# Regrouping the second experts into five and three rows, starting the second attention two units earlier, and dividing its values instead of its weights

### What does this kernel compute?

```python
# second attention: over channels, one head
h = (xn - mean) / sqrt(var + 1e-5) * norm_w + norm_b
q, k, v = split(h @ qkv_w.T + qkv_b)            # read as (128 channels, 512) each
w = softmax(q @ k.T / sqrt(512), axis=-1)       # 128 x 128 a row
a = (w @ v) @ proj_w.T + proj_b + xn
# second experts: 8 experts, each token goes to 2 of them, 80 places an expert and row
buf[e, b, place] = xn[b, token]
y = relu(buf @ W1[e] + b1[e]) @ W2[e] + b2[e]   # 128 -> 512 -> 128
f[token] = sum of p * y[e, b, place] over the token's two picks
out = x + a * silu(f)
```

### What was edited?

The groups of batch rows are now five and three (`GROUPS_E`), so units 0 to 7 are 400 slots wide and units 8 to 15 are 240 wide. The base addresses follow, and the GpSimd gathers of rows 0 to 4 wait for units 0 to 7. Attention slots stand in the units from unit 6 on (`C_FROM`), so the tail has 30 slots. The tables for `take_z` and `gate` have other slots. `cwT` no longer waits for `weights`: it transposes the undivided exponentials, and ScalarE multiplies the applied values by the reciprocal sum as it takes them out of PSUM.

```diff
+GROUPS_E = (5, B - 5)
+GROUP_ROW = (0, GROUPS_E[0])
+GROUP_BASE = (0, E1 * CAP * GROUPS_E[0])
+WIDTH_E = tuple(CAP * n for n in GROUPS_E)
+WIDEST = max(WIDTH_E)
+def chunks_of(n):
+    w = WIDTH_E[n // E1]
+    return w // P, w % P
...
-        TAKE_Z = {16: 0, 24: 1, 32: 2, 36: 3, 44: 4, 52: 5, 60: 6, SLOTS_C: 7}
-        GATES = {18: 0, 26: 1, 34: 2, 38: 3, 46: 4, 54: 5, 62: 6, SLOTS_C + 1: 7}
+        TAKE_Z = {19: 0, 26: 1, 33: 2, 40: 3, 46: 4, 53: 5, 61: 6, SLOTS_C: 7}
+        GATES = {21: 0, 28: 1, 35: 2, 42: 3, 48: 4, 55: 5, 63: 6, SLOTS_C + 1: 7}
+        C_FROM = 6
...
-            sp.wait_ge(scattered.sem, scattered.at(B // 2, 0))
+            sp.wait_ge(scattered.sem, scattered.at(GROUPS_E[0], 0))
...
                 if name == "apply":
                     act.wait_ge(aT_ps.sem, r + 1)
-                    act.activation(aT[r % 2], c_bank(i), ACT.Copy).then_inc(aT_ready.sem, 1)
+                    act.wait_ge(csum_ready.sem, r + 1)
+                    act.activation(aT[r % 2], c_bank(i), ACT.Copy, scale=csum[:, r % 2:r % 2 + 1]).then_inc(aT_ready.sem, 1)
...
-                dve.reciprocal(csum[:, r % 2:r % 2 + 1], csum[:, r % 2:r % 2 + 1])
-                dve.drain()
-                dve.tensor_scalar(cw[:, r % 2, :], cw[:, r % 2, :], csum[:, r % 2:r % 2 + 1], None, ALU.mult
-                                  ).then_inc(cw_ready.sem, 1)
+                dve.reciprocal(csum[:, r % 2:r % 2 + 1], csum[:, r % 2:r % 2 + 1]).then_inc(csum_ready.sem, 1)
...
-                if n == E1 - 1:
-                    dve.wait_ge(xn1_kept.sem, xn1_kept.at(B, 0))
+                if n == C_FROM - 1:
                     hnorm(0)
...
                 if name == "cwT":
-                    pe.wait_ge(cw_ready.sem, r + 1)
+                    pe.wait_ge(cexp_done.sem, r + 1)
                     pe.transpose(out_[:, 0:C], cw[:, r % 2, :], ident[:, :]).then_inc(cwT_ps.sem, 1)
...
-                if n >= E1:
+                if n >= C_FROM:
                     c_slot(slot)
```

More of the change, by code:

```diff
@@ L62 @@
 PARTS = ((0, 0), (0, 1), (1, 0))
-assert C == P and NS * P == ROWS_E and E1 == B and TILES0 % NT == 0
+assert all(w > P and w % P for w in WIDTH_E) and C == P and NS * P == ROWS_E and E1 == B and TILES0 % NT == 0
 class Signal:
@@ L136, in build @@
         v2 = fb[:, 0:4096].rearrange("p (e m c) -> p e m c", e=E1, m=HM1)
-        xg = [fb[:, 5120 + 384 * i:5504 + 384 * i].rearrange("p (s c) -> p s c", c=C) for i in range(2)]
+        xg = [fb[:, 5120 + 512 * i:5632 + 512 * i].rearrange("p (s c) -> p s c", c=C) for i in range(2)]
         c2_b = fb[:, 4096:5120].rearrange("p (e c) -> p e c", e=E1)
@@ L240, in build @@
         xn0T = [xnT[:, :], facc[:, :, :].rearrange("p t c -> p (t c)")]
[L242 to L248, removed]
+        hid = [[a[:, m, 0:WIDEST] for a in pair for m in range(2)] for pair in ((h1, hu), (ht, hh))]
+        y_sb = [wv_flat[:, 512 * i:512 * (i + 1)].rearrange("p (s c) -> p s c", c=C) for i in range(2)]
+        hn = [xn, fb[:, 6144:6656].rearrange("p (t c) -> p t c", t=NT)]
         n_flat = n_all[:, :, :, :].rearrange("p a k c -> p (a k c)")
@@ L902, in _ @@
             for r in range(B):
[L903 removed]
+                if r in GROUP_ROW:
                     for half in range(2):
[L905 removed]
+                        pool.wait_ge(y_stored[half], 32 * (E1 // 2) * (group_of(r) + 1))
                 if r >= 3:
@@ L1200, in _ @@
             for n in range(UNITS_E):
-                slot = 4 * (n - E1)
+                slot = 4 * (n - C_FROM)
                 relu(n, 0)
@@ L1222, in _ @@
                     act.activation(xn_all[:, B - 1, :], flat(xn1), ACT.Copy).then_inc(xn1_kept.sem, 16)
-            for i in range(4 * E1, SLOTS_C):
+            for i in range(4 * (UNITS_E - C_FROM), SLOTS_C):
                 evacuate_c(i)
@@ L2089, in turned_in @@
                 pe.wait_ge(*(guard or (xT_low.sem, n)))
-                for s in range(3):
-                    w = P if s < 2 else HALF - 2 * P
+                k, left = chunks_of(n)
+                for s in range(k + 1):
+                    w = P if s < k else left
                     ins = pe.transpose(tr[:, s * P:s * P + w], xg[n % 2][0:w, s, :], ident[0:w, 0:w])
@@ L2100, in up, with down, down_chunk @@
                 for i, (w, x_) in enumerate(PARTS):
-                    ins = pe.matmul(bank(m)[:, 0:HALF], v1_hl(n % E1, w)[:, m * P:(m + 1) * P], xT_hl[n % 2][x_],
+                    ins = pe.matmul(bank(m)[:, 0:WIDTH_E[n // E1]], v1_hl(n % E1, w)[:, m * P:(m + 1) * P], xT_hl[n % 2][x_][:, 0:WIDTH_E[n // E1]],
                                     start=(i == 0), stop=(i == 2))
                 ins.then_inc(up_ps.sem, 1)
-            def down(n, s):
+            def down(n, i):
+                k, left = chunks_of(n)
+                for s in range(k + 1):
+                    if min(s, 2) == i:
+                        down_chunk(n, s, k, left)
+            def down_chunk(n, s, k, left):
                 if s == 0:
@@ L2163, in _ @@
             for n in range(UNITS_E):
-                slot = 4 * (n - E1)
+                slot = 4 * (n - C_FROM)
+                if n == C_FROM:
+                    pe.wait_ge(sa_read.sem, sa_read.at(B - 1, 1))
                 up(n, 0)
```

79 lines of the change are left out of this document (44 added, 35 removed).

### What does the profiler show before the change?

The page is one execution under the profiler, slowest core; times in us unless marked ns, Lnnn a source line. Parts: engine busy times, 40 slices in busy tenths (PEclk is TensorE's granted clock), DMA queues, the critical chain, the costliest instruction groups (busy, mean ns, idle before and its releaser), DMA issues.

```text
span 1441.2 us, 32467 instructions
## 1 busy us (share of the span) xinstructions
PE 1344.9 (93%) x10039; PEld 1187.9 (82%) x10039; DVE 1007.4 (70%) x3163; ACT 879.5 (61%) x2257; POOL 845.3 (59%) x1675
## 2 busy tenths in 40 slices
PE   5999998998999999999999999999999999899964
PEld 4548897887899899899889988998998899788842
DVE  7817774666778677677768767776877777545765
ACT  3546775445677677677667667776767777522321
POOL 6257884443776665756656575565557576633462
PEclk9999999999999999999999999999999999999997
DMA  7017002423300000000000000000000000012231
GB/s 256 8 59 240 24 25 83 126 82 93 108 20 4 18 16 9 18 12 9 9 14 17 8 18 13 9 7 16 16 9 11 20 11 5 20 51 77 62 86 40
DMA packets 70203, 62.26 MB, mean 43 GB/s; under 512 B 10904, under 2 KB 58115, under 8 KB 70034
## 3 DMA queue, kind: packets, MB, share of 16 engines
q1 hardware_dynamic: 61842, 44.96, 10.3%
q0 software_dynamic: 8192, 15.23, 3.7%
HBM read 32.88 MB, written 25.17 MB: 40 GB/s over the span
## 4 chain that ended last, share of the span: by engine, by line
PE 79%; DVE 8%; issue 5%; POOL 4%; ACT 2%; DMA 1%; DVEq 1%; POOLq 0%; SPq 0%
PE sa L1895 17%; PE sc L1873 15%; PE mb L1902 13%; PE tr L1884 9%; PE sc L1732 4%; PE sc L1832 3%; PE mb L2113 2%; PE sc L1875 2%; DVE kept L1413 2%; PE sa L1737 1%; PE tr L1737 1%; POOL attn L799 1%; PE sc L2101 1%; POOL x_slots L770 1%; PE sc L1854 1%
## 5 line engine op out<-in xcount | busy, mean ns | idle before, releaser
L799 POOL TENSOR_SCALAR attn<-kept,rden 128x128 f32<-128x128 f32 (+3 forms) x512 | 289.4, 565 | 324.2 <-DVE rden L1417 299.1
L1406 DVE MAX8 top<-sc 128x8 f32<-128x144 f32 (+3 forms) x512 | 263.2, 514 | 221.4 <-PE sc L1875 219.4
L1873 PE MATMUL sc<-k_hl,x_hl 128*128 128x272 f32 (+3 forms) x1920 | 371.4, 313 | 3.2 <-DVE k_hl L1398 1.7
L1895 PE MATMUL sa<-wv,attnT 128*128 128x128 f32 x2560 | 370.8, 276 | 0.0
L1032 ACT ACTIVATE attnT<-tr 128x128 f32<-128x128 f32 (+3 forms) x512 | 223.2, 436 | 227.0 <-PE tr L1884 225.1
L1895 PEld LDWEIGHTS sa<-wv,attnT 128*128 128x128 f32 x2560 | 326.3, 192 | 2.0 <-issue 1.8
L1873 PEld LDWEIGHTS sc<-k_hl,x_hl 128*128 128x128 f32 x1920 | 282.0, 190 | 23.2 <-issue 13.0
L1026 ACT ACTIVATE ex<-sc,nmax 128x144 f32<-128x144 f32 (+3 forms) x512 | 276.9, 541 | 16.7
L1413 DVE SCALAR_TENSOR_TENSOR kept<-sc,top,ex 128x144 f32<-128x144 f32 (+3 forms) x512 | 284.3, 555 | 2.5 <-ACT ex L1026 0.8
L1884 PE MATMUL tr<-ident,attn 128*128 128x128 f32 x1280 | 229.5, 277 | 25.5 <-POOL attn L799 23.6
L1884 PEld LDWEIGHTS tr<-ident,attn 128*128 128x128 f32 x1280 | 138.9, 142 | 35.8 <-POOL attn L799 31.4
(11 more groups left out here) (334 smaller groups left out, 1935.8 us busy)
## 6 DMA issues: line engine op xcount, KB each, us to landing
x_slots<-sg SPq DMA_DIRECT2D x1, 4608.0 KB, 17.1
y_slots<-wv SPq DMA_DIRECT2D x18, 256.0 KB, 2.3
x_slots<-sg SPq DMA_DIRECT2D x1, 2560.0 KB, 16.5
y_pick<-x_slots SPq DMA_DIRECT2D x10, 256.0 KB, 2.8
fb<-L_ffn_b SPq DMA_DIRECT2D x2, 1024.0 KB
attn<-x_slots SPq DMA_DIRECT2D x8, 256.0 KB, 3.3
arena<-L_attn_x SPq DMA_DIRECT2D x8, 256.0 KB, 3.3
fb<-L_ffn_W SPq DMA_DIRECT2D x8, 256.0 KB, 6.3
```

The costliest lines, as they stand in the source:

```text
L799: pool.tensor_scalar(dst, src[:, NM:NM + P * (t + 1)], rden[:, t:t + 1], 1.0, ALU.mult, ALU.mult).then_inc(attn_ready.sem, 1)
L1406: dve.max(top8[:, t, :], src).then_inc(top_done.sem, 1)
L1873: pe.matmul(dst[:, lo:hi], x_hl[:, a, t * P:(t + 1) * P], k_hl[:, m, k, lo:hi], start=(i == 0), stop=(i == 2 and hi < w), skip_group_check ...
L1895: ins = pe.matmul(sa[:, t * C:(t + 1) * C], src[:, j * P:(j + 1) * P], wv[:, j, k, :], start=False, stop=False, skip_group_check=True)
```

### What were the times without the change?

| | us |
|---|---|
| median of 3 runs (1442.06 to 1442.7) | 1442.65 |
| the profiled execution | 1442.93 |
| its span on the core | 1441.2 |
| PE / DVE / ACT / POOL busy | 1344.9 / 1007.4 / 879.5 / 845.3 |
| mean granted TensorE clock, as a share of full | 0.988 |

### What happened to the run time?

Run time went down by 1.0%.

| | before | after |
|---|---|---|
| median | 1442.68 us (4 runs, 1442.06 to 1443.95) | 1428.02 us (4 runs, 1427.88 to 1429.69) |
| ratio | | 0.9898, 95% interval 0.9886 to 0.9911 |
| the profiled execution, its span | 1442.93, 1441.2 | 1427.88, 1426.1 |
| first unit starts | 1255.65 | 1257.75 |
| last unit ends, and so the units' length | 1371.43, 115.78 | 1375.70, 117.95 |

The change makes the kernel 14.7 us faster. The profiled spans differ by 15.06 us: the tail is 19.30 shorter, the units are 2.17 longer, and the first unit starts 2.10 later. Three executions of the experiments' jobs, at 2206, 3101 and 5009 us, lie far outside all others and are in none of the medians given.

What follows compares the result with a forecast made beforehand. TensorE's work was taken to bound the units, a chain of waits the tail. Terms +0.3, -1.1, +5.8, +2.3, -13.85, -0.4, -5.1, -3.1 summed to -15.1, giving 1427.5 us against the median; forecast 1425 to 1431, 8-in-10 range 1421 to 1435.

Steps and rivals of the forecast that it cites:

- The price of a matmul by its width: Expert units: three fp32r matmuls take 0.55 us at 400 columns and 0.36 at 240, against 0.45 at 320.
- the rival of the dear narrow matmul: Expert units: 240-wide fp32r matmuls take four passes, +27 us, 1454.5; chance 0.04, shared with a heavy stall.
- What the grouping saves in work: Expert units: five and three rows change TensorE's work by +0.3 us over eight pairs, bounds -1.9 to +3.2.
- a chunk costs 0.89 us whether 128, 112 or 16 slots are in it: `down` in the expert units: chunk cost stays the same because its 128 moving columns stay.
- Eight slots: Units 6 and 7: taking in a row's eight attention slots adds 5.81 us of TensorE work.
- The scatter's wait: Unit 7: TensorE's 1.11 us wait for unit 8's input, delivered by the last row's scatter, goes away.
- VectorE in the narrow units: Units 11 to 15: VectorE runs late behind `gate` and `take_z(0)`, +2.3 us, bounds 0 to +7.
- The tail loses a row, and the order of its periods: Tail: one row fewer -13.85 us, first steps -0.4, two periods at 11.3 -5.1, last row's end -3.1.
- the clock rival: Tail: TensorE rests less, its clock stays at 2.4 GHz, periods 10.5; 1421 to 1425 us, chance 0.14.
- The gathers of rows 5 to 7: Tail: they start 3.6 us after the last unit, take 9.9 each, and stay hidden with 5 us to spare.

Runs made afterwards that it cites:

- e1: The changed kernel with groups of four and four batch rows in place of five and three; 1432.38 us, ratio 0.9938.
- e5: The kernel before with only the division moved: undivided exponentials transposed, ScalarE scales the applied values; 1440.47 us, ratio 0.9983.
- e7: The kernel before with both the division moved and the tables putting gates behind `cmax`; 1434.31 us, ratio 0.9947.
- e2: The changed kernel with attention slots from unit 8 on, so 38 slots in the tail; 1430.73 us, ratio 0.9916.
- e9: The changed kernel with `take_z` and `gate` of row 0 two slots later and of row 1 one slot later; 1425.37 us, ratio 0.9881.
- e8: The changed kernel with twelve unused bf16 matmuls on TensorE behind each `cw` of the tail; 1421.86 us, ratio 0.9863.
- e10: The changed kernel with both e8's unused matmuls and e9's later slots; 1424.23 us, ratio 0.9874.
- e3: The changed kernel with the weights divided again by VectorE ahead of the transpose; 1434.77 us, ratio 0.9943.
- e4: The changed kernel with `take_z` and `gate` of rows 4 to 6 back at their old slots, ahead of `cmax`; 1432.5 us, ratio 0.9927.
- e6: The kernel before with only the `take_z` and `gate` tables moved, the division staying on the weights; 1441.3 us, ratio 0.9996.
- e11: e10 with two more unused matmuls after slot 65 and four after slot 67; 1421.84 us, ratio 0.9855.
- e12: e8 with attention slots from unit 8 on, 38 slots in the tail; 1425.43 us, ratio 0.9876.

### Why was the prediction right, and where its terms were not?

The predicted 1427.5 us came 0.5 from the median, and the sum of -15.1 against -15.06 in the profiled spans. That close an agreement is luck. The units came 5.1 us cheaper than forecast, the tail 3.15 dearer, and 2.1 came ahead of the first unit. Inside the units two terms were far off as well, with opposite signs.

*The price of a matmul by its width.* Right. Three of 240 columns take 0.34 us in the chain of waits (forecast 0.36) and three of 400 take 0.55:

```profile
1289.36 0.55 PE sc L2121 x3
...
1318.69 0.34 PE sc L2121 x3
1319.03 0.89 PE mb L2139 x8
```

So the rival of the dear narrow matmul has no ground. 0.34 / 3 is 113 ns, where the Trainium skill's rule of 107 ns for a weight load ("TensorE: Matmul & The Clock Gate", section "LDWEIGHTS (loading the stationary operand)") would have it; the trace agrees there. The prediction's argument against the rule, 0.29 / 3 = 97 ns at 144 columns, was a misreading: 0.29 us is what the chain gives to the group, and in the trace of before no two consecutive 144-column score matmuls of a group start less than 109 ns apart. The medians from start to start are 117 ns at 256 columns, 129 at 272, 148 at 320 and, in units of the changed kernel, 114 at 240 and 184 at 400.

*What the grouping saves in work.* This term was mis-sized: +0.3 forecast, -3.9 measured, by PE's busy time in the units of e1 (115.01 us) and of the changed kernel (111.06), which have the same slots in the same units. A wide unit costs what was forecast: without slots it went from 5.38 to 6.72 us (+1.34, forecast +1.39). A narrow one saves more than the 1.36 forecast: unit 10, busy throughout in both, takes 7.33 us in e1 and 5.29 in the changed kernel, 2.04 less. The step that failed is "a chunk costs 0.89 us whether 128, 112 or 16 slots are in it". The old third chunk had 64 slots; its two groups, with the change to the next shape, took 1.02 us in the chain of waits of before. That is 0.13 of the 0.68 missing here. The widths give 0.08 more and the transposes (0.42 for three, 0.21 for two) 0.11; the other 0.4 I can't place.

*Eight slots.* e1 against before gives their price without the grouping. PE's busy time is 115.01 against 111.28 us, and 1.5 of the latter is the clock: unit 1 of before ran at a granted clock of 0.77 and took 7.32 us, but 5.79, 5.80 and 5.80 in e5, e7 and e1 at 1.00. So eight slots cost 5.2 us of work, where the forecast had 5.8 (taken out of the changed kernel, in e2, they free 6.7).

*All of the units.* The two stretches as windows, after and before:

```profile
1257.75:1375.70 117.95, 111.06 (x798) 98.60 (x799) 73.15 (x192) 36.52 (x79) 52.05 (x65) 1.00 0.23 64
```

```profile
1255.65:1371.43 115.78, 111.28 (x765) 95.96 (x766) 66.51 (x172) 34.47 (x73) 44.72 (x59) 0.99 0.23 63
```

Work changed by +5.2 for the slots, -3.9 for the grouping and -1.5 for the clock that fell in unit 1 before and not after: -0.2. The last has nothing to do with the change. The time without work rose by 2.4 (4.50 to 6.89). The forecast was +6.1 of work and +1.2 of waits.

*The scatter's wait.* Right: unit 7 is 8.90 us, all busy.

*VectorE in the narrow units.* The mechanism (work queued behind `gate(0)`, with a `take_z` whose data come just in time) and the place were right, the size 2.3 was too small: units 11 to 15 hold 4.35 us of idle time, 0.39 before, half of it the wait of 2.30 in unit 12, which begins with a gather 1.96 us late. e9 took 1.6 us off the units by moving that `take_z` two slots. e1, with wide units and the same slots, has no idle time there: the lateness belongs to the narrow units.

*The tail loses a row, and the order of its periods.* This term was mis-sized on the other side: -22.45 forecast, -19.3 measured, and the two periods taken at 11.3 account for 3.1 of the 3.15 us. The direction of each part held: `cmax` ahead of `gate`, the transpose right behind the exponential, and the last row from the second `qk` on took 15.78 us (forecast 15.8, before 18.9). The periods came 12.80 and 12.92. The forecast allowed the second `qk` 0.9 to 1.6 us and assumed that the clock falls as often as before; it fell as often, but for 6.8 us at a time in place of 3.4. It stayed low through `qk`, `apply` and the second `qk`, 2.04, 1.91 and 1.87 us in the order of time, where e8 at 2.4 GHz shows 1.10, 1.02 and 1.13. e8 shows that this is the cause by taking it away: periods of 11.43 and 10.52. e9, whose tail has the same instructions, shows a step between: its period with a fall of 3.4 us takes 11.92, the one with a fall of 6.8 takes 13.18. The period of 12.80 of the changed kernel and that of 11.92 of e9, by windows (their granted clocks are 0.73 and 0.86):

```profile
1381.63:1394.43 12.80, 9.52 (x35) 6.38 (x36) 8.49 (x24) 3.14 (x6) 9.75 (x11) 0.73 0.34 89
```

```profile
1380.40:1392.32 11.92, 8.48 (x35) 5.60 (x36) 8.50 (x25) 3.13 (x6) 9.18 (x10) 0.86 0.35 94
```

So the clock rival's condition was met and its conclusion failed: TensorE rests less (3.24 and 3.19 us in a row, 4.04 before), and the clock fell for longer. The rest before the change, in the order of time:

```profile
1400.71 0.30 PE L2146 MATMUL sc<-ident,ex 128*128 128x128 f32 x1 [4.04 <-DVE ex L1625]
```

With TensorE busy in the wait it stayed up. The Trainium skill's "activity releases the throttle" ("TensorE: Matmul & The Clock Gate", Part 1) agrees with e8, and the 1421 to 1425 that the prediction gave this rival is where e8 landed.

*The gathers of rows 5 to 7.* Hidden, as forecast, but not for the reason given. Their start is no longer set by the last unit alone: forty gathers of rows 0 to 4 stand ahead of them on GpSimd. Row 5's first, at 1379.08, follows its predecessor after 0.34 us, where the usual pause is 0.30. In e9 and e10, whose last unit ends earlier, it comes 6.3 us after that end instead of 3.4, behind the queue. This is why e10 gains nothing from shorter units.

*The start of the first unit.* No term for it: +2.1 us. Over the twelve kernels of the experiments, which do the same work ahead of that point, it lies between 1254.9 and 1259.6, so I don't put it down to the change; why it wanders was not tried.

*By edits.* Undoing one edit of the changed kernel at a time costs 4.4 us (groups), 2.7 (early slots), 4.5 (gates' slots) and 6.8 (division) by the medians. The profiled executions show where:

| us | first unit starts | units | tail | units and tail |
|---|---|---|---|---|
| before | 1255.7 | 115.8 | 66.7 | 182.5 |
| after | 1257.8 | 118.0 | 47.4 | 165.4 |
| e1 | 1256.0 | 118.1 | 52.8 | 170.9 |
| e2 | 1257.8 | 110.5 | 56.8 | 167.2 |
| e3 | 1257.7 | 120.4 | 52.5 | 172.9 |
| e4 | 1259.6 | 119.7 | 50.0 | 169.7 |
| e5 | 1258.5 | 113.9 | 64.1 | 178.1 |
| e6 | 1254.9 | 117.5 | 64.1 | 181.6 |
| e7 | 1258.5 | 113.8 | 59.2 | 173.0 |
| e8 | 1256.1 | 118.0 | 42.5 | 160.5 |
| e9 | 1258.1 | 116.4 | 46.6 | 163.0 |
| e10 | 1257.1 | 116.4 | 44.3 | 160.7 |
| e11 | 1256.1 | 116.4 | 44.3 | 160.6 |
| e12 | 1258.0 | 110.5 | 52.2 | 162.7 |

These are single executions, and in each the clock fell where it happened to: unit 1 holds a fall in before (1.5 us) and e6 (3.0), unit 12 one in e3 (2.2) and e4 (1.7). The gates' slots and the division overlap: added to the kernel before, they take 2.7 and 2.6 us off the tail alone and 7.6 together. The prediction priced the two as one and so didn't say this; my own expectation for e3, +2.5 to 3, missed it.

### What carries over to other kernels?

An edit that takes an engine out of a wait and one that reorders that engine's queue can be worth more together than the sum of the two: in the last row here, 0.8 and 0.0 us alone and 3.5 together. Look at what stands between producer and consumer on the waited-for engine's queue, and test the pair.

A total that comes out right can hide terms that don't. The grouping's 3.9 us of saved work and 3.8 us of new waits left no mark on the units' length; only a control with the same slots and the busy time beside it showed both.

Where a chain of short waits lets TensorE's clock fall, the matmuls behind the wait are priced at the lower level, all of them until the clock is back. Unused matmuls of 2.75 us in the wait took 4.9 us off the tail here. The fastest kernels of this study, e8 and e11 at 1421.86 and 1421.84 us, are the changed kernel with them, some 1.4% under the kernel before. The gathers are the next bound: `take_z` of the last row waits 1.82 us for them in e10 and 1.79 in e11, and not at all in e8.

### What did the runs show of the hardware that was not expected?

- A shorter wait did not mean a shorter fall of the clock. Before, TensorE rested 4.04 us in each row and the granted clock fell for 3.4 us (1387.5 to 1390.9, 1401.1 to 1404.5); after, it rested 3.24 and 3.19 us and the clock fell for 6.8 (1387.4 to 1394.2, 1401.0 to 1407.9). Nor does the rest alone set it: e9 rested 3.25 and 3.15 us, and the clock fell for 3.4 (1388.1 to 1391.5) and then for 6.8 (1398.3 to 1405.2). What sets the length was not tried.
- The clock also fell inside unit 12 in e3 (1349.9 to 1353.3) and e4 (1351.5 to 1354.9), after the wait of 2.3 us for `y_of` that the changed kernel has too, at 1347.98, without a fall. The unit took 10.27 and 9.72 us there, 8.05 in the changed kernel.
- ScalarE's copy of 512 columns with a scale per partition takes 0.69 us, without one 0.60 (L1207, and the same copy in e3, L1206; medians of eight). In the last row TensorE's `proj` waits for the copy.
- GpSimd's gathers most often keep a pitch of 1.25 us (0.95 busy, 0.30 between), in every kernel here, but some take up to 2.0. Over the 64 of the changed kernel the mean is 1.32, where the prediction took 1.24.
